# Scores by quads of heads with split queries and keys, and a float32 projection

**Trace summary.** The page is one execution under the profiler, slowest core; times in us unless marked ns, Lnnn a source line. Parts: engine busy times, 40 slices in busy tenths (PEclk is TensorE's granted clock), DMA queues, the critical chain, the costliest instruction groups (busy, mean ns, idle before and its releaser), DMA issues.

```text
span 112.0 us, 2018 instructions
## 1 busy us (share of the span) xinstructions
PE 103.4 (92%) x613; PEld 81.0 (72%) x613; DVE 80.6 (72%) x197; ACT 69.1 (62%) x146; POOL 69.2 (62%) x108
## 2 busy tenths in 40 slices
PE   5968999999999999999999999999979999999910
PEld 2213598666787787978787779998858797899910
DVE  4086665696898699988979796739634776479882
ACT  5005548269987653878687547675564645786870
POOL 7100889958999997999803123313888443699830
PEclk9999999999999999999999999999999999999997
DMA  2999985000000000000000000000000000000244
GB/s 73 225 342 396 411 302 222 0 0 0 6 3 0 0 6 6 0 0 0 0 0 0 6 0 0 0 6 3 0 0 0 0 6 0 0 3 6 96 138 141
DMA packets 3899, 6.71 MB, mean 60 GB/s; under 512 B 1328, under 2 KB 2736, under 8 KB 3632
## 3 DMA queue, kind: packets, MB, share of 16 engines
q1 hardware_dynamic: 3744, 6.43, 16.7%
q10 hardware_dynamic: 144, 0.14, 0.5%
HBM read 5.52 MB, written 1.05 MB: 59 GB/s over the span
## 4 chain that ended last, share of the span: by engine, by line
PE 76%; POOL 6%; DMA 5%; DVE 4%; issue 3%; ACT 3%; POOLq 0%; DVEq 0%; ACTq 0%
PE bank L961 12%; PE bank L984 11%; PE bank L1039 10%; PE bank L1028 9%; PE bank L898 7%; PE bank L968 6%; DMA xT_mem<-xT_dram 5%; PE bank L909 4%; PE bank L874 4%; PE bank L959 3%; PE bank L1005 3%; PE bank L938 2%; PE bank L884 2%; PE bank L1008 1%; POOL hid_hi L398 1%
## 5 line engine op out<-in xcount | busy, mean ns | idle before, releaser
L961 PE MATMUL bank<-kblk,qT 128*128 128x512 f32 x32 | 16.3, 592 | 0.0
L288 DVE SCALAR_TENSOR_TENSOR sh<-bank,early,pr 128x512 f32<-128x512 f32 (+1 forms) x12 | 9.0, 750 | 9.6 <-ACT pr L488 9.6
L984 PE MATMUL bank<-vblk,prT 128*128 128x34 f32 x128 | 15.7, 268 | 0.0
L984 PEld LDWEIGHTS bank<-vblk,prT 128*128 128x128 f32 x128 | 15.6, 192 | 0.2
L488 ACT ACTIVATE pr<-bank,early 128x512 f32<-128x512 f32 (+1 forms) x12 | 8.2, 685 | 9.7 <-PE bank L1039 9.7
L742 DVE TENSOR_REDUCE nmax<-bank 128x8 f32<-128x512 f32 x16 | 11.0, 685 | 3.1 <-PE bank L961 3.1
L553 ACT ACTIVATE prT<-bank 128x512 f32<-128x512 f32 x16 | 9.5, 594 | 5.6 <-PE bank L968 5.5
L968 PEld LDWEIGHTS bank<-const,pr 128*128 128x128 f32 x64 | 7.8, 141 | 6.9 <-issue 6.6
L398 POOL TENSOR_TENSOR hid_lo<-sh,hid_hi 128x512 fp32r<-128x512 f32 x7 | 9.0, 1297 | 6.1 <-ACT hid_hi L494 6.0
L567 ACT ACTIVATE pr<-sh 128x512 f32<-128x512 f32 x16 | 10.0, 627 | 4.5 <-DVE sh L746 4.5
L1028 PE MATMUL bank<-xT_hi,gu_hi 128*128 128x512 f32 x44 | 12.7, 406 | 0.0
(11 more groups left out here) (129 smaller groups left out, 258.8 us busy)
## 6 DMA issues: line engine op xcount, KB each, us to landing
ffn_mem<-gu_dram SPq DMA_DIRECT2D x1, 1408.0 KB, 8.5
xT_mem<-xT_dram SPq DMA_DIRECT2D x2, 512.0 KB, 5.9
xT_mem<-x_dram SPq DMA_DIRECT2D x1, 1024.0 KB, 4.7
out_dram<-ffn_mem SPq DMA_DIRECT2D x8, 128.0 KB, 1.7
ffn_mem<-dw_dram SPq DMA_DIRECT2D x1, 768.0 KB, 9.8
wqkv<-wqkv_dram SPq DMA_DIRECT2D x1, 384.0 KB, 5.8
wo<-wo_dram SPq DMA_DIRECT2D x1, 256.0 KB, 6.6
early<-early_dram ACTq DMA_DIRECT2D x1, 134.5 KB, 2.2
```

What stands on the lines that cost most here:

```text
L288: nc.vector.scalar_tensor_tensor(out=hidf[0:rows, n % 3, :], in0=up, scalar=us[0:rows, i:i + 1], in1=sil[0:rows, n % 2, :], op0=ALU.mult, ...
L961: mm(score_bank(k)[:, :], qT[:, half, tok(g)], kblk[:, b, half, :, :], start=False, stop=True).then_inc(s_scores, 1)
L984: last = mm(pv_bank[:, at:at + 2 * (HD + 1)], prT[:, k % 3, j, :], vblk[:, g // NT, kv, :, :], start=True, stop=True)
```

**Timings so far.**

| what | before |
|---|---|
| median of three | 113.91 us (113.5 to 114.01) |
| profiled execution, its own time | 113.72 us |
| its span in the profile | 112.0 us |
| TensorE products, busy over the span | 103.4 us, 92% |
| VectorE, ScalarE, GpSimd, busy over the span | 80.6, 69.1, 69.2 us |
| TensorE, busy from 25 to 70 us | 45.0 of 45 us |
| GpSimd, busy from 30 to 35 and from 35 to 40 us | 4.86 and 4.86 of 5 us |
| share of TensorE in the chain of waits | 76% |
| ScalarE's first copy of FFN weights (`gu_hi`) starts at | 25.46 us |
| TensorE's granted clock over the span | 0.993 |

**Computes.**

```python
imp = (gelu(x @ W1 + b1) @ W2 + b2)[..., 0]
_, idx = top_k(imp, 64); idx = sort(idx)
x_sel = take_along_axis(x, idx[..., None], axis=1)
k, v = split(x_sel @ Wkv, 2, axis=-1)          # 4 heads of 16
k = rope(k, idx); q = rope(x @ Wq, positions)  # q: 16 heads of 16
scores = einsum('bhld,bhkd->bhlk', q, repeat(k, 4)) * 16 ** -0.5
scores = where(idx > position, -1e9, scores)
attn = softmax(scores) * sigmoid(imp[idx])
x = layernorm(x + einsum('bhlk,bhkd->bhld', attn, repeat(v, 4)) @ Wo)
x = layernorm(x + ((silu(x @ gate * gs) * (x @ up * us)) @ down) * ds)
```

**Modification.** Each tile's queries are split after rope into a high part (`query_high`, a ScalarE copy to float32r) and a low part (`query_low`, a GpSimd subtraction). Four heads' high parts (64 rows) over their low parts (64 rows) are one transposed operand, so a tile has four transposes, not two. The keys are split too: `keys_a` holds the high keys in both row halves, `keys_b` the low keys in the upper half and zeros in the lower. A half's scores are four single-pass products of 256 columns in place of one float32 product of 512. The projection becomes two float32 products in place of six float32r ones, and its `oT_lo`, `wo_hi` and `wo_lo` go away. The last qkv products of TensorE are moved ahead of the steps, and GpSimd's program is put in another order.

```diff
-        QT_AT, NORM_LAG, OT_LAG, WO_LAG, LN_LAG = -3, 4, 5, 6, 6
+        QT_AT, HI_AT, NORM_LAG, OT_LAG, WO_LAG, LN_LAG = -2, -3, 4, 5, 6, 6
...
+            def query_low(g):
+                pool.wait_ge(s_qhi, g + 1)
+                pool.tensor_tensor(qhl[:, g % QR_BUFS, :, 1, :], qr[:, g % 2, :].rearrange("p (q d) -> p q d", d=QROWS),
+                                   qhl[:, g % QR_BUFS, :, 0, :].bitcast(F32), ALU.subtract).then_inc(s_qlo, 1)
...
             for g in range(G):
                 rope(g)
-                if g == NT - 1:
-                    pool.wait_ge(s_wo_hi, 1)
-                    pool.tensor_tensor(wo_lo, wo[:, :, :], wo_hi.bitcast(F32), ALU.subtract).then_inc(s_wo_lo, 1)
+                if g == NT + 1:
+                    gu_low(2)
+                    query_low(NT)
+                    gu_low(3)
+                if g == NT + 3:
+                    norm1(0)
+                if g == 2:
                     gu_low(0)
+                if g == 3:
                     gu_low(1)
                 if g == NT:
                     for c in range(NT):
                         pick(c)
-                    gu_low(2)
-                if g == NT + 1:
-                    gu_low(3)
-                if g == NT + 2:
-                    norm1(0)
+                elif g < G - 1:
+                    query_low(g)
             for g in range(1, G):
+                if g == 2:
+                    query_low(G - 1)
...
+            def query_high(g):
+                act.wait_ge(s_qr, g + 1)
+                if g >= QR_BUFS:
+                    act.wait_ge(s_qTp, g - QR_BUFS + 1)
+                act.activation(qhl[:, g % QR_BUFS, :, 0, :], qr[:, g % 2, :].rearrange("p (q d) -> p q d", d=QROWS), ACT.Copy).then_inc(s_qhi, 1)
+
+            def keys_high(b):
+                act.wait_ge(s_kT, b + 1)
+                act.activation(khs[:, b, :], sel_bank[:, 0:QUADS * KS], ACT.Copy).then_inc(s_khs, 1)
...
+                g = tile_at(step, HI_AT)
+                if g is not None and g > 1:
+                    query_high(g)
                 if step == 0:
                     take_imp(1)
-                    act.wait_ge(l_wo, 16)
-                    act.activation(wo_hi, wo[:, :, :], ACT.Copy).then_inc(s_wo_hi, 1)
...
+                for half in range(DC):
+                    spread(kT, P, 2 * half, keys_a, s_ka)
+                    if half == 0:
+                        v.tensor_tensor(low, kT[0:QROWS, :], khs[0:QROWS, b, :].bitcast(F32), ALU.subtract).then_inc(s_klo, 1)
+                        dve.wait_ge(s_klo, b + 1)
+                    spread(low, QROWS, 2 * half, keys_b, s_kblk)
...
             def qT_mm(g):
-                pe.wait_ge(s_qr, g + 1)
+                pe.wait_ge(s_qlo, g + 1)
...
-                two_transposes(oT_bank, qr[:, g % QR_BUFS, :], s_qTp)
+                for q in range(QUADS):
+                    last = nc.tensor.transpose(oT_bank[:, q * P:(q + 1) * P],
+                                               qhl[:, g % QR_BUFS, q, :, :].bitcast(F32).rearrange("p n d -> p (n d)"), ident)
+                last.then_inc(s_qTp, 1)
...
-                mm(score_bank(k)[:, :], qT[:, half, tok(g)], kblk[:, b, half, :, :], start=False, stop=True).then_inc(s_scores, 1)
+                outs = [score_bank(k)[:, q * QH * KS:(q + 1) * QH * KS] for q in range(2)]
+                pe.wait_ge(s_ka, DC * b + half + 1)
+                for q in range(2):
+                    mm(outs[q], stack_a[:, g % ST_BUFS, 2 * half + q, :], keys_a[:, b, 2 * half + q, :, :], start=False, stop=False)
+                    if q == 0:
+                        pe.wait_ge(s_kblk, DC * b + half + 1)
+                    last = mm(outs[q], stack_a[:, g % ST_BUFS, 2 * half + q, :], keys_b[:, b, 2 * half + q, :, :], start=False, stop=q == 1)
+                last.then_inc(s_scores, 1)
...
                 for c in range(DC):
-                    for wh in (wo_hi, wo_lo):
-                        mm(wo_bank[:, 0:D], oT[:, g % 2, c, :], wh[:, c, :], start=c == 0 and wh is wo_hi, stop=False)
-                pe.wait_ge(s_oTlo, g + 1)
-                for c in range(DC):
-                    last = mm(wo_bank[:, 0:D], oT_lo[:, g % 2, c, :], wo_hi[:, c, :], start=False, stop=c == DC - 1)
+                    last = mm(wo_bank[:, 0:D], oT[:, g % 2, c, :], wo[:, c, :], start=c == 0, stop=c == DC - 1)
```

More of the change, by code:

```diff
@@ L25 @@
 COPIES = P // KS
+QUADS = KVH
+QH = H // KVH
+QROWS = QH * HD
 THETA = 10000.0
@@ L54 @@
 BLK_AT = HALFM_AT + 2
-ONE_AT = BLK_AT + HH
+ONE_AT = BLK_AT + QH
 CW = ONE_AT + 1
@@ L119, in layer_kernel @@
         ones = const[:, ONE_AT:ONE_AT + 1]
-        blk = const[:, BLK_AT:BLK_AT + HH]
+        blk = const[:, BLK_AT:BLK_AT + QH]
         identb = sb("identb", [P, KS], BF16)
@@ L133, in layer_kernel @@
         ks = sb("ks", [P, NB, KVH, HD])
-        krep = sb("krep", [P, NB, KVH, H // KVH, HD])
-        imp = krep[:, :, :, :, :].rearrange("p b k r d -> p (b k r d)")
-        kblk = sb("kblk", [P, NB, DC, HH, KS])
+        khs = hid_hi[:, NB + 1, :].rearrange("p (b n) -> p b n", b=NB)
+        key_mem = hid_lo[:, :, :].rearrange("p s t -> p (s t)")
+        KEYW = NB * QUADS * QH * KS
+        keys_a = key_mem[:, 0:KEYW].rearrange("p (b q h k) -> p b q h k", b=NB, q=QUADS, h=QH)
+        keys_b = key_mem[:, KEYW:2 * KEYW].rearrange("p (b q h k) -> p b q h k", b=NB, q=QUADS, h=QH)
         vblk = sb("vblk", [P, NB, KVH, 2, HD + 1])
         maskT = sb("maskT", [P, NB, L], BF16)
-        QR_BUFS = 4
+        QR_BUFS, ST_BUFS = 3, 3
         qraw = sb("qraw", [P, G, D])
@@ L143, in layer_kernel @@
         qs = sb("qs", [P, 2, D])
-        qr = sb("qr", [P, QR_BUFS, D])
-        qT = sb("qT", [P, DC, NB * L])
+        qr = sb("qr", [P, 2, D])
+        qhl = sb("qhl", [P, QR_BUFS, QUADS, 2, QROWS], F32R)
+        stack_a = sb("stack_a", [P, ST_BUFS, QUADS, P], F32R)
         nmax = sb("nmax", [P, 3, HH])
@@ L151, in layer_kernel @@
         o = sb("o", [P, 2, D])
[L152 to L155, removed]
+        oT = sb("oT", [P, 2, DC, P])
         Y1_BUFS = 3
         y1 = sb("y1", [P, Y1_BUFS, D])
+        krep = y1[:, 0:2, :].rearrange("p n (k r d) -> p (n k) r d", k=KVH // 2, r=2 * QH)
+        imp = qraw[:, 0:2, :].rearrange("p n d -> p (n d)")
         st1 = sb("st1", [P, G, 6])
@@ L163, in layer_kernel @@
         idle = sb("idle", [P, 4])
-        warm = maskT[:, 0, :]
+        warm = ahead[:, 0, :]
         epsc = sb("epsc", [P, 1])
@@ L183, in layer_kernel @@
             sem(n) for n in ("l_early", "l_const", "l_qkv", "l_table", "l_x", "l_wo", "l_gu", "l_dw", "l_ds"))
-        names = """warm xhi xlo xhi1 xlo1 wqkv_hi wqkv_lo gu_hi gu_lo dw_hi dw_lo lo_sum flagp flag order row identb ones eps half hone h hT impb imp ownp impc iotap rank S2 eg eg1 gate
-            qkv qraw qc qs qr qTp qT selp sel kc ks krep kT kblk gatem vblk maskT
-            scores nmax sh pr prTp prT pv rden o oTp oT oTlo wo_hi wo_lo wo y1 st1 mv1 ve1 rs1 nm1 x1 x1Tp x1T x1lo
+        names = """warm xhi xlo xhi1 xlo1 wqkv_hi wqkv_lo gu_hi gu_lo dw_hi dw_lo lo_sum flagp flag order row identb keyid ones eps half hone h hT impb imp ownp impc iotap rank S2 eg eg1 gate
+            qkv qraw qc qs qr qhi qlo qTp qT selp sel kc ks krep kT khs ka klo kblk gatem vblk maskT
+            scores nmax sh pr prTp prT pv rden o oTp oT wo y1 st1 mv1 ve1 rs1 nm1 x1 x1Tp x1T x1lo
             gup sil hidf hhi hlo hlo_dve down z2 y2 y2_pool st2 mv2 sd2 rs2 nm2 x2 x2_last stored""".split()
         s = {n: sem("s_" + n) for n in names}
-        (s_warm, s_xhi, s_xlo, s_xhi1, s_xlo1, s_wqkv_hi, s_wqkv_lo, s_gu_hi, s_gu_lo, s_dw_hi, s_dw_lo, s_lo_sum, s_flagp, s_flag, s_order, s_row, s_identb, s_ones, s_eps, s_half, s_hone, s_h, s_hT, s_impb, s_imp, s_ownp, s_impc, s_iotap, s_rank, s_S2, s_eg, s_eg1,
-         s_gate, s_qkv, s_qraw, s_qc, s_qs, s_qr, s_qTp, s_qT, s_selp, s_sel, s_kc, s_ks, s_krep, s_kT,
+        (s_warm, s_xhi, s_xlo, s_xhi1, s_xlo1, s_wqkv_hi, s_wqkv_lo, s_gu_hi, s_gu_lo, s_dw_hi, s_dw_lo, s_lo_sum, s_flagp, s_flag, s_order, s_row, s_identb, s_keyid, s_ones, s_eps, s_half, s_hone, s_h, s_hT, s_impb, s_imp, s_ownp, s_impc, s_iotap, s_rank, s_S2, s_eg, s_eg1,
+         s_gate, s_qkv, s_qraw, s_qc, s_qs, s_qr, s_qhi, s_qlo, s_qTp, s_qT, s_selp, s_sel, s_kc, s_ks, s_krep, s_kT, s_khs, s_ka, s_klo,
          s_kblk, s_gatem, s_vblk, s_maskT, s_scores, s_nmax, s_sh, s_pr, s_prTp, s_prT, s_pv, s_rden, s_o,
-         s_oTp, s_oT, s_oTlo, s_wo_hi, s_wo_lo, s_wo, s_y1, s_st1, s_mv1, s_ve1, s_rs1, s_nm1, s_x1, s_x1Tp, s_x1T, s_x1lo, s_gup, s_sil,
+         s_oTp, s_oT, s_wo, s_y1, s_st1, s_mv1, s_ve1, s_rs1, s_nm1, s_x1, s_x1Tp, s_x1T, s_x1lo, s_gup, s_sil,
          s_hidf, s_hhi, s_hlo, s_hlo_dve, s_down, s_z2, s_y2, s_y2_pool, s_st2, s_mv2, s_sd2, s_rs2, s_nm2, s_x2, s_x2_last, s_stored) = (s[n] for n in names)
@@ L345, in _ @@
                            allow_small_or_imprecise_dtypes=True).then_inc(s_row, 1)
```

(105 more changed lines are left out.)

**Effect.** New time over old: 1.275, so slower.

| what | before | after |
|---|---|---|
| median | 113.70 us (113.45 to 114.01) | 145.41 us (144.14 to 147.21) |
| ratio to before | 1 | 1.275, 95% interval 1.266 to 1.284 |
| profiled execution, its own time | 113.72 us | 144.14 us |
| its span | 112.0 us | 142.3 us |
| TensorE products, busy | 103.4 us | 119.7 us |

A forecast was written before the change was run, and what follows sets the result against it. The prediction took TensorE as the bound from about 20 to 83 us: 3.6 us saved there against some 6.5 us of stall behind GpSimd, 3 us slower. It forecast 117.0 us, range 113.0 to 120.5, slower 0.74.

The forecast's parts named there:

- TensorE has 3.6 us less work: TensorE's sum: scores save 6.4 us; more transposes cost 1.8, the projection 0.6, longer key transposes about 0.4; net about 3.6.
- TensorE is the bound from about 20 us to 83: Kernel before: TensorE busy without a gap from about 20 to 83 us, with the chain of waits through it.
- GpSimd's added work sets the delay, 2 to 3 us of stall at tile 2 and 3 to 5 at tile 4: Transposes wait for ScalarE's copy and GpSimd's 0.73 us subtraction; GpSimd's work ends near 39.5 us, TensorE wants it near 37.
- the one gap of GpSimd: After the third rope: tile 2's subtraction stands behind the first gu_lo piece, which needs ScalarE's gu_hi copy; 3 to 4 us idle.
- 6.5 of stall: TensorE's stalls at tiles 2 and 4 together, some 6.5 us against the 3.6 saved.

**Why the prediction was right in its direction and wrong in its size.**

The forecast was 117.0 us (113.0 to 120.5), slower by 3; measured were 145.4 us, slower by 31.7.

**Main cause.** The change splits each tile's queries in two operations on two engines: ScalarE copies the high part, then GpSimd subtracts to make the low half, for which TensorE's transposes wait. ScalarE's copy stands in its program behind the softmax of the very step after which TensorE wants the transposes. TensorE waited six times for a low half (13.8 us), and the granted clock fell to half during or soon after the longer waits, for some 37.6 us of the span by its mean of 0.868. With the copy moved one step earlier and nothing else, the kernel took 131.2 us; with the split made by GpSimd alone, 127.9 us, in spite of 5.6 us more work there. Four of the waits (tiles 3, 5, 6 and 7, 10.6 us) ended with such a copy. The one at tile 2 (2.83 us) is of another kind: there the low half stood behind a piece of the FFN weights' low parts (`gu_low`) in GpSimd's program, and the wait stayed at 2.83 us with the copy earlier.

**"TensorE has 3.6 us less work": about right.** At full clock a half-tile's scores take 0.22 us for the mask and four times 0.12, 0.70 against 1.08 before: 6.1 us saved, 6.4 forecast. The projection takes 0.94 us, not 0.86. With these two the same sum gives 2.7 us. This saving never reached the end, because TensorE was no longer the bound in the stage where it was made. "TensorE is the bound from about 20 us to 83" held to 72 us: from there to 84 us the chain of waits of the kernel before runs through ScalarE, VectorE and GpSimd, though TensorE is busy 10.0 of 10 us from 70 to 80.

**"GpSimd's added work sets the delay, 2 to 3 us of stall at tile 2 and 3 to 5 at tile 4": the step that failed.** The subtraction was priced rightly (0.73 us, eight times; GpSimd is busy 5.8 us more), and so, nearly, was the one gap of GpSimd, 3 to 4 us after the third rope (4.15 measured). But the hand-over to ScalarE was priced as work, not as a place in a program. GpSimd was idle 23.7 us for ScalarE's copies. At tile 2 TensorE waited 2.83 us, as forecast; at tile 4, where 3 to 5 us were forecast, it did not wait, as by then it was late itself, at half clock from 41 to 50 us; the longest wait was at tile 5 (4.61 us), which the sum held to be free. Part of that one comes from a term that the sum left out: the key blocks on VectorE take about 3.0 us in place of 1.28, and they stood ahead of the softmax that the copy had to follow. GpSimd's order and load are real, but second: on top of the earlier copy, low halves ahead of the weight pieces gave back 5.2 us more (126.0 us), and taking the weight pieces away another 4.2 (121.7 us).

**The lower clock: missing from the sum.** The forecast took TensorE's rows at full clock throughout. After the wait of 2.83 us at tile 2 the granted clock was 0.50; at that level eight unchanged products took 1.55 us in place of 0.81. The Trainium skill ("TensorE: Matmul & The Clock Gate", What's actually happening) gives the same two levels, 1.2 and 2.4 GHz, and lets them follow TensorE's recent work; the trace agrees, with granted clocks of 0.50 and 1.00. How much this term weighs shows with the copy one step earlier: TensorE then waits 2.83 us at tile 2 and 2.83 at tile 4 for low halves, 5.7 us where the forecast had 6.5 of stall, and the kernel still takes 131.2 us, at a clock of 0.923 and with further waits.

Two runs, one execution each, show that it is the waits and not the new products: filler products in the waits, with all else as changed, gave a clock of 0.978 and 138.4 us, and the kernel before with one wait of 5.86 us put in fell to 0.946 and 122.4 us. Short waits are not all alike: the kernel before with single waits of up to 1.3 us at four tiles kept 0.997 and took 118.6 us, while in the changed kernel with the copy earlier, the low halves first and no weight pieces, waits of 0.69 and 1.00 us close together (TensorE busy 3.46 us from 50 to 55) were followed by 0.68 from 55 to 60.

**What stays open.** With the earlier copy, the new order and no weight pieces, the changed kernel is still 7.6 us slower than the kernel before without them (114.1 us). The lower clock is little of that, as one execution with a granted clock of 1.00 took 120.9 us. The trace shows waits for the output tile that shares a bank with the next transposes (2.1 us) and the longer key blocks on VectorE; they were not tried one by one. Nor was any other part of the change (the projection, the qkv products moved ahead, the transposes one step later) put back alone.

**What to carry to other kernels.**

When a change puts a hand-over between two engines in front of a third that runs in order, find the place of each part in its engine's program and what it stands behind there; GpSimd's busy time showed 5.8 us more where its wait for ScalarE's copies was 23.7. An operand that has been ready for long (the rope of tile 5 was done at 46 us, its copy came at 59) belongs ahead of that step's softmax, not behind it: with the copy one step earlier, TensorE no longer waited for that tile's low half. Where TensorE is the bound, price a repeated wait twice: for itself, and for the work behind it at half clock (one wait of 5.86 us cost the kernel before 8.6).

**What the runs showed of the hardware.**

Two fills of memory on GpSimd held up an operation of VectorE. In the kernel before with two fills put in ahead of the rope of tile 2, the first mask operation of VectorE lasted 6.74 us, about as long as the two fills beside it; in the kernel before it took 0.94, and the second mask of this run 0.48. The timelines of the two engines:

```profile
19.21 6.74 DVE L661 TENSOR_SCALAR maskT<-row,sel 128x512 bf16<-128x512 f32 x1
```

```profile
19.13 3.94 POOL L419 MEMSET hid_lo<- 128x4608 f32 x1
23.01 2.65 POOL L420 MEMSET hid_hi<- 128x3072 f32 x1
```

The operation ends 0.29 us after the second fill. The Trainium skill ("SBUF — State Buffer", Who interferes with whom) says that GpSimd and VectorE's two-port modes lock a shared pair of memory ports, and that the loser "fully blocks"; the 6.74 us agree with that if the mask operation ran in such a mode, which no trace shows. So this run's wait of TensorE came from the mask and the key blocks behind it, from 20.9 us on, and not from the rope of tile 2, for which it was meant.
